# A decoder layer on eight cores: moving dBu and the softmax normalising to GpSimd, the scaling of k to ScalarE, taps and copies of pT to VectorE

## The edit

- GpSimd makes dBu of chunks 1 to 6 (each at the end of the attention step ahead of its scan), VectorE keeps chunks 0 and 7.
- GpSimd normalises the probabilities of the last two steps; ScalarE did.
- ScalarE scales k in every step; VectorE did from step 2 on. ScalarE no longer copies the first half of pT in steps 0 to 5, and takes both halves in steps 6 and 7.
- VectorE takes both halves of pT in steps 0 to 5, scans before it takes kT, and computes all eight taps of the convolution; ScalarE made four of them.
- VectorE scales the c_proj weights, at the end of its scans; ScalarE did.
- Sums of magnitudes, decays and the order at the end are moved, and the counts of warm matmuls change.

```diff
-FILL = (48, 24, 16, 14, 14, 8, 40)
+FILL = (18, 28, 14, 14, 14, 8, 40)
-CHUNKS_AT = [[], [], [0], [1], [2], [3]]
+CHUNKS_AT = [[], [], [0], [1], [2], [3], [4]]
...
 # GpSimd
+            def normalize_last():
+                for t in range(LT):
+                    pool.wait_ge(last_rsinv, t + 1)
+                    for j in range(REP):
+                        k = t * REP + j
+                        p = probs[:, (STEPS - 1) % 2, t, j]
+                        nc.gpsimd.tensor_scalar(p, p, rsinv[:, (STEPS - 1) % 2, k:k + 1], 1.0, ALU.mult, ALU.mult)\
+                            .then_inc(last_normed, 1)
+
+            for s in range(STEPS - 1):
                 normalize(s)
                 if s + 4 in SPLIT:
                     split_weights(s + 4)
-            add_y(3)
+                for k in CHUNKS_AT[s]:
+                    input_of(pool, k + 1)
+                    if s + 2 < STEPS:
+                        add_y(k)
+
             input_of(pool, LATE)
-            for k in range(4, CHUNKS):
-                add_y(k)
+            normalize_last()
+            add_y(4)
+            add_y(5)
+            add_y(LATE)
+            add_y(LATE + 1)
             sum_states(pool, 1)
...
 # ScalarE
             def norm(s):
                 take_qkv(s)
                 for t in range(LT):
                     squares(s, t)
                 inverse_norms(s)
+                scale_k(s)
...
             take_qkv(1)
+            take_qT(0)
             silu_magnitude(1)
...
-                take_pT(s - 1)
...
             take_last_kT()
-            sum_magnitudes(1, 1)
-            normalize(STEPS - 2)
+            decay(5)
 
             exponentials(STEPS - 1)
             take_pT(STEPS - 2)
-            normalize_last()
-            scale_weights(0)
+            decay(LATE)
+            sum_magnitudes(1, 0)
             take_late_attn()
-            decay(LATE)
-            take_pT(STEPS - 1, range(2))
             decay(LATE + 1)
+            sum_magnitudes(1, 1)
+            take_pT(STEPS - 1)
+            scale_up_weights()
             for j in range(REP):
                 act.wait_ge(last_pv, j + 1)
                 nc.scalar.activation(attnT[:, HEADS - REP + j], PD[:, j, 0:L], ACT.Copy)\
                     .then_inc(last_attn, 1)
             round_weights(0)
-            scale_weights(1)
...
 # VectorE, all taps
+            def add_tap(i, k):
+
+                src = PC[:, i, k:k + L]
+                if k == 0:
+                    nc.vector.tensor_scalar(conv[:, i], src, cw_sb[:, i, 0:1], cb_sb[:, i:i + 1], ALU.mult, ALU.add)\
+                        .then_inc(tap_added[i], 1)
+                else:
+                    dve.wait_ge(tap_added[i], k)
+                    nc.vector.scalar_tensor_tensor(conv[:, i], src, cw_sb[:, i, k:k + 1], conv[:, i],
+                                                   ALU.mult, ALU.add).then_inc(tap_added[i], 1)
...
+            def scale_down_weights():
+
+                dve.wait_ge(winv_ready, 2)
+                nc.vector.tensor_scalar(pr_sb, pr_sb, winv[:, 1:2], ROUND, ALU.mult, ALU.add).then_inc(w_scaled[1], 1)
...
                 row_max(s)
-                if s > 0:
-                    take_k(s + 1)
+                if s == 3:
+                    output_of(0)
...
-                if s >= 2:
-                    input_of(dve, CHUNKS_AT[s][0])
-                take_kT(s + 1)
-                if s == STEPS - 3:
-                    magnitude_of(0)
...
+                if s == 2:
+                    input_of(dve, 0)
                 if s > 2:
                     scan(CHUNKS_AT[s][0])
+                take_kT(s + 1)
...
                 if s == 2:
+                    scan(CHUNKS_AT[s][0])
                     take_qkv(s + 2)
-                    scan(CHUNKS_AT[s][0])
...
             row_max(STEPS - 2)
-            take_k(STEPS - 1)
             take_pT(STEPS - 3)
-            input_of(dve, 4)
             scan(4)
             invert_sums(STEPS - 2)
             take_attn(STEPS - 3)
+            output_of(4)
 
             row_max(STEPS - 1)
-            output_of(4)
             invert_last_sums(0)
-            take_pT(STEPS - 2)
+            magnitude_of(0)
             invert_last_sums(1)
-            input_of(dve, 5)
             scan(5)
             input_of(dve, LATE + 1)
             output_of(5)
             scan(LATE)
-            magnitude_of(1)
             output_of(LATE)
             scan(LATE + 1)
             output_of(LATE + 1)
+            magnitude_of(1)
+            scale_down_weights()
...
+            sum_states(dve, 0)
             for t in range(LT):
                 dve.wait_ge(wo_done, t + 1)
                 moments(0, t, x1p)
-            sum_states(dve, 0)
```

More of the change, by code:

```diff
@@ L147, in decoder_layer @@
         attnT = sb("attnT", [P, HEADS, L])
-        taps = probs[:, 0].rearrange("p t j l -> p (t j) l")
         x1 = sb("x1", [P, LT, HID])
@@ L221, in decoder_layer @@
         in_done = sem("in_done")
-        tap_added = sem("tap_added")
+        tap_added = [sem(f"tap{i}_added") for i in range(DC)]
         silu_abs = sem("silu_abs")
@@ L245, in decoder_layer @@
         dA_ready = sem("dA_ready")
-        dBu_ready = sem("dBu_ready")
-        late_dBu_ready = sem("late_dBu_ready")
+        dBu_ready = [sem(f"dBu{b}_ready") for b in range(2)]
         prod_ready = sem("prod_ready")
@@ L259, in decoder_layer @@
         first_split = sem("first_split")
-        tap_ready = sem("tap_ready")
-        half_conv = sem("half_conv")
         ssq_ready = sem("ssq_ready")
@@ L342, in input_of @@
                               b_all[:, q * SN:(q + 1) * SN], ALU.mult)\
-                .then_inc(late_dBu_ready if k == LATE else dBu_ready, 1)
+                .then_inc(dBu_ready[k % 2], 1)
         def sum_states(eng, i):
@@ L469, in add_y @@
                         .then_inc(y_added, 1)
-            for s in range(STEPS - 2):
-                for k in CHUNKS_AT[s - 1] if s >= 1 else []:
-                    add_y(k)
+            def normalize_last():
[7 more added lines that the diff above has]
+            for s in range(STEPS - 1):
                 normalize(s)
@@ L509, in inverse_norms, with scale_k @@
                 nc.scalar.activation(rinv[:, s % 2], lnr[:, s % 2], ACT.Exp, scale=-0.5).then_inc(rinv_ready, 1)
+            def scale_k(s):
+                act.wait_ge(rinv_ready, s + 1)
+                for t in range(LT):
+                    r = t * (REP + 1) + REP
+                    k = qkv[:, s % 3, t, REP * HD:(REP + 1) * HD]
+                    last = nc.scalar.activation(k, k, ACT.Copy, scale=rinv[:, s % 2, r:r + 1])
+                last.then_inc(k_norm_ready, 1)
             def norm(s):
@@ L524, in take_last_kT @@
                 nc.scalar.activation(kT[:, :], PB[:, 1, 0:L], ACT.Copy, scale=wqk[:, 0:1]).then_inc(kT_ready, 1)
[L526 to L540, removed]
             def take_late_attn():
@@ L547, in take_late_attn, with take_pT @@
                                      ACT.Copy).then_inc(attn_ready, 1)
-            def take_pT(s, halves_of=(0,)):
+            def take_pT(s):
                 act.wait_ge(pT_done, s + 1)
-                for c in halves_of:
+                for c in range(LT):
                     nc.scalar.activation(pT[:, c], probsT(s, c), ACT.Copy).then_inc((pT_half0, pT_half1)[c], 1)
@@ L591, in sum_magnitudes, with scale_up_weights, round_weights @@
                     .then_inc(abs_ready, 1)
[L593 to L597, removed]
+            def scale_up_weights():
+                act.wait_ge(winv_ready, 1)
+                nc.scalar.activation(fc_sb, fc_sb, ACT.Copy, bias=ROUND, scale=winv[:, 0:1]).then_inc(w_scaled[0], 1)
+            def round_weights(k):
+                act.wait_ge(w_scaled[k], 1)
+                nc.scalar.activation((w1r, w2q)[k], (fc_sb, pr_sb)[k], ACT.Copy, bias=-ROUND)\
+                    .then_inc(w_rounded[k], 1)
             act.wait_ge(xT_in, 16)
             nc.scalar.activation(xT_parts[0][:, :, :], xT_sb[:, :, :], ACT.Copy).then_inc(x_split, 1)
[L603 to L608, removed]
             act.wait_ge(w_in[WHOLE], 16)
@@ L613, in silu_magnitude @@
             def silu_magnitude(i):
-                act.wait_ge((tap_added, half_conv)[i], (TAPS, TAPS - 1)[i])
+                act.wait_ge(tap_added[i], TAPS)
                 nc.scalar.activation(sig[:, i], conv[:, i], ACT.Abs).then_inc(silu_abs, 1)
[L617 to L623, removed]
             squares(0, 0)
@@ L634, in _ @@
                 nc.scalar.activation(sig[:, i], sig[:, i], ACT.Exp, scale=-1.0).then_inc(silu_exp, 1)
-            take_qT(0)
             for i in range(DC):
@@ L658, in _ @@
             inverse_norms(2)
+            scale_k(2)
             act.wait_ge(sp_abs, DC)
@@ L683, in _ @@
                     sum_magnitudes(0, 0)
-                    sum_magnitudes(0, 1)
                 if s == STEPS - 3:
                     decay(4)
-                    decay(5)
```

(43 more changed lines are left out.)

## What the kernel has to compute

```
# 1. attention: 16 heads of 128, 8 kv heads
q = rms_norm(x @ Wq.T, q_norm_w); k = rms_norm(x @ Wk.T, k_norm_w); v = x @ Wv.T
scores = q @ k^T * HEAD_DIM**-0.5
scores[(col >= L - 128) & (col <= row)] = -inf
x = layernorm(x + (softmax(scores) @ v) @ Wo.T)
# 2. selective state space layer on ctx (B, L, 128), gated by x; 256 channels, 16 states
u = silu(causal_conv(ctx @ in_proj.T, 4 taps) + conv_b)
dt_low, Bm, Cm = split(u @ x_proj.T)
dt = softplus(dt_low @ dt_proj.T + dt_b); A = -exp(A_log)
for each token: state = state * exp(dt * A) + (dt * u) * Bm;  y = sum_n state * Cm
x = layernorm(x + (y + D * u) * silu(x))
# 3. feed-forward with ternary weights (256 -> 1024 -> 256)
w = scale * clip(round(w / scale), -1, 1), scale = mean(abs(w))
h = relu(x @ w1)**2, rounded to 255 steps of its row maximum
x = layernorm(x + h @ w2)
```

## Baseline

| | before |
|---|---|
| time, median | 125.57 us |
| the profiled execution's own time | 125.16 us |
| its span, slowest core | 123.4 us (cores: 121.9 to 123.4) |
| TensorE (PE) busy | 110.2 us, 89% |
| VectorE (DVE) busy | 92.9 us, 75% |
| ScalarE (ACT) busy | 96.2 us, 78% |
| GpSimd (POOL) busy | 39.1 us, 32% |
| granted TensorE clock, by core | 0.989 to 1.0 |

### Its profile

How to read it: one execution, slowest core, us unless ns; L and a number is a source line. 1 busy time by engine, 2 the same in 40 slices (tenths; PEclk the granted TensorE clock), 3 DMA queues, 4 the chain that set the end, 5 groups by cost and what they waited for, 6 DMA issues and landing times. The chain is left out here.

```text
span 123.4 us, 2081 instructions; the slowest of 8 cores (121.9 to 123.4 us)
## 1 busy us (share of the span) xinstructions
PE 110.2 (89%) x682; PEld 79.1 (64%) x682; DVE 92.9 (75%) x163; ACT 96.2 (78%) x300; POOL 39.1 (32%) x53
## 2 busy tenths in 40 slices
PE   6968997999599999699999998899999999999940
PEld 6854574568468675456557546667868989875820
DVE  0044995854998989998995898297599989976841
ACT  4064959999998989896999979997799579971711
POOL 5200796039452050024047009006400943400000
PEclk9999999999999999999999999999999999999995
DMA  5798296506698899605004005000000000000001
GB/s 109 163 293 263 56 328 187 163 8 146 96 317 226 183 295 404 266 29 169 4 0 170 0 5 162 8 0 0 0 8 0 3 0 0 5 3 0 0 0 43
DMA packets 3835, 12.69 MB, mean 103 GB/s; under 512 B 456, under 2 KB 880, under 8 KB 3696
## 3 DMA queue, kind: packets, MB, share of 16 engines
q1 hardware_dynamic: 3824, 12.55, 34.4%
HBM read 12.40 MB, written 0.16 MB: 102 GB/s over the span
## 5 line engine op out<-in xcount | busy, mean ns | idle before, releaser
L458 POOL TENSOR_SCALAR probs<-probs,rsinv 128x256 f32<-128x256 f32 x24 | 13.0, 560 | 37.9 <-DVE rsinv L955 37.9
L859 DVE TENSOR_TENSOR_SCAN st<-dA,dBu 128x1024 f32<-128x1024 f32 x8 | 19.1, 2393 | 0.6 <-ACT dA L580 0.4
L1163 PE MATMUL PC<-kT,qT 128*128 128x256 f32 x64 | 18.0, 403 | 1.0 <-ACT qT L519 0.9
L565 ACT ACTIVATE probs<-PC,nbias,rinv 128x256 f32<-128x256 f32 x32 | 17.6, 562 | 1.3 <-DVE nbias L830 0.7
L1114 PE MATMUL PD<-warm 128*128 128x128 bf16 x238 | 16.1, 231 | 1.2 <-DVE warm L763 1.0
L1114 PEld LDWEIGHTS PD<-warm 128*128 128x128 bf16 x238 | 15.2, 104 | 2.1 <-DVE warm L763 1.0
L1123 PE MATMUL PA<-w_sb,xT_sb 128*128 128x512 f32 x32 | 15.0, 595 | 1.6 <-DMA w_sb<-in_w_qkvT 1.6
L499 ACT ACTIVATE square<-qkv 128x128 bf16<-128x128 f32 x48 | 14.3, 303 | 1.9 <-DVE qkv L772 1.7
L1222 PE MATMUL PA<-wo_sb,attnT 128*128 128x256 f32 x64 | 15.1, 381 | 0.0
L580 ACT ACTIVATE dA<-dt,A 128x255 f32<-128x255 f32 x32 | 13.7, 507 | 0.8 <-DVE st L859 0.8
L1163 PEld LDWEIGHTS PC<-kT,qT 128*128 128x128 f32 x64 | 10.1, 190 | 6.4 <-issue 1.4
(11 more groups left out here) (161 smaller groups left out, 208.2 us busy)
## 6 DMA issues: line engine op xcount, KB each, us to landing
w_sb<-in_w_qkvT SPq DMA_DIRECT2D x8, 512.0 KB, 6.5
b_all<-b_scratch SPq DMA_DIRECT2D x4, 512.0 KB, 10.6
wo_sb<-in_w_oT SPq DMA_DIRECT2D x1, 2048.0 KB, 19.1
c_all<-c_scratch SPq DMA_DIRECT2D x4, 256.0 KB, 10.7
w_sb<-in_c_fc SPq DMA_DIRECT2D x2, 512.0 KB, 12.1
w_sb<-in_c_projT SPq DMA_DIRECT2D x2, 512.0 KB, 4.3
xT_sb<-in_xT SPq DMA_DIRECT2D x1, 256.0 KB, 5.5
x_sb<-in_x SPq DMA_DIRECT2D x1, 256.0 KB, 19.1
```

The costliest lines, as they stand in the source:

```text
L458: last = nc.gpsimd.tensor_scalar(probs[:, s % 2, t, j], probs[:, s % 2, t, j], rsinv[:, s % 2, t * REP + j:t * REP + j + 1], 1.0, ALU.mult ...
L565: last = nc.scalar.activation(probs[:, s % 2, t, j], PC[:, t, j * L:(j + 1) * L], ACT.Exp, bias=nbias[:, s % 2, k:k + 1], scale=rinv[:, s ...
L859: nc.vector.tensor_tensor_scan(st[:, :, :].rearrange("p n l -> p (n l)"), dA[:, k % 2].rearrange("p n l -> p (n l)"), dBu[:, k % 2].rearra ...
L1163: nc.tensor.matmul(PC[:, t, j * L:(j + 1) * L], qT[:, j * L + t * P:j * L + (t + 1) * P], kT[:, :], start=True, stop=False)
```

## Measured

The kernel now needs 1.4% more time.

The changed kernel takes 127.5 us (median of the executions compared; 127.61 of all), against 125.49 for the kernel before: a ratio of 1.014, 95% interval 1.011 to 1.018. By that ratio it is slower by 1.4%; the two medians differ by 2.0 us. The forecast was 122.9 us. (The rows of the kernel before are of its slowest core, core 3.)

A forecast was written before the change was run, and what follows sets the result against it. From about 48 us TensorE's work was taken to set the time; 125.6 less 2.2 (TensorE's gaps) less 0.5 (VectorE's lag at the end) gave 122.9 us, range 121.0 to 125.0.

The forecast's parts named there:

- waits on k and on qT: TensorE's gaps before the transposes of q and k and for qT; 2.2 of 4.4 us of gaps counted as removed.
- the three waits named: TensorE's gaps of 1.26 and 1.00 us before the transposes of q and k, and 0.92 us for the first pair's qT.
- the lag of VectorE behind TensorE at the end: From the last output projection (102.5) to VectorE's moments (103.7): 1.2 us, of which 0.5 us was counted as gain.
- The scaling of c_proj: Work that VectorE gains from the change, put at about 1.1 us.
- the last normalising on GpSimd: GpSimd's last normalising of the probabilities: should end near 91 us, while TensorE needs it at 96.0.
- The strongest objection in the prediction: GpSimd's dBu (2.36 us) excludes VectorE's scans; TensorE waits 0.9 us or more in four stages; end near 129 us; chance 0.05.

## Review

### Why the prediction was wrong

**The gain in TensorE's program came out, in part by luck.** The forecast counted 2.2 us for waits on k and on qT that the change removes. TensorE finished the last output projection at 100.2 us instead of 102.1 on the median core, 2.0 us sooner. But the three waits named lost more (0.92, 1.26 and 1.00 us became 0, 0.38 and 0), and two waits that the forecast did not have came in near 46 to 50 us (0.96 and 0.69 us). Together TensorE's waits fell by 1.6 us; where the other 0.4 us come from was not followed up.

**The step that failed is the lag of VectorE behind TensorE at the end.** From the end of the output projection to the first moments it was 1.1 us before (the forecast read 1.2), and the forecast had it shrink by 0.5 us because VectorE's scans could begin sooner. The scans did begin sooner, by more than the 2 us expected: the scan of chunk 5 at 87.3 instead of 90.9 us on the median core, the last one at 96.8 instead of 99.5. But the lag grew to 4.2 us (104.4 less 100.2). That is the main cause of the outcome: what the change put between VectorE's last scan and the moments, 3.8 us. With the scaling of c_proj back on ScalarE and the state sum back behind the moments, the moments started at 101.0 us, and with TensorE's pauses bridged as well the kernel took 123.84 us, 0.985 of the kernel before (0.980 to 0.990). So the rest of the change is a gain, and this part, with the clock that it cost, turned it into a loss.

Three terms were mis-sized or left out:

- The scaling of c_proj was put at 1.1 us and measured 2.12. With it alone back on ScalarE the moments came 1.4 us earlier. GpSimd's addition of 128x512 began 0.23 us before it and ended 1.03 us after its start; the remaining 1.09 us is the size that the forecast had. That the surplus is waiting is read from these times, not tested by itself.
- The state sum, moved from behind the moments to ahead of them, was in the diff and not in the sum. It costs 0.94 + 0.43 us there, and saves nothing behind: VectorE then stands idle 1.28 us, waiting for ScalarE's gate. With it behind the moments again the moments came a further 1.9 us earlier.
- Of the last normalising on GpSimd the forecast asked only whether it would be done before TensorE needs it. It was: it ended at 91.3 us, and TensorE transposed at 93.2. What it pushed back was GpSimd's additions, and with them VectorE's product of chunk 6, which waited 1.17 us. With the normalising alone back on ScalarE the moments came 1.2 us earlier, and the ratio to the kernel before was 1.001 (0.996 to 1.006) instead of 1.014.

**The clock was left out altogether.** TensorE became early and VectorE did not, and the fill behind the output projection was cut from 48 to 18 warm matmuls. So TensorE paused 4.25 us on all eight cores, the granted clock fell from 1.00 to 0.50 (1.2 GHz), the 42 warm matmuls queued behind the pause took 3.8 to 4.7 us instead of 2.5, and the next real matmuls stood behind them. With 88 warm matmuls in that place and nothing else changed, the kernel took 126.2 us instead of 127.5, and its ratio to the kernel before was 1.006 (1.003 to 1.009) instead of 1.014. The remaining 0.6% is the later moments. By the Trainium skill, "TensorE: Matmul & The Clock Gate", section "What's actually happening", a throttled clock is the default and activity releases it; the traces agree, with 1.00 through the join on all eight cores of the kernel with 88 warm matmuls, and 0.50 behind the pause without them.

**The strongest objection in the prediction was the right mechanism in another place.** It had GpSimd's dBu holding up VectorE's scans in the attention steps, and gave that little. It was little there: the scans of chunks 1 to 4 took 2.27 or 2.28 us each. GpSimd's dBu of chunks 2 to 4 fell mostly on VectorE's row maximum, read from PSUM, which took 1.23 us beside it as it does alone. A product beside GpSimd's dBu, though, took 2.22 us instead of 0.68, and GpSimd's normalising beside the first scan 3.87 us instead of 1.84; these two made the 1.65 us of waits near 46 to 50 us. Beside the dBu of chunks 5 and 6 the product of chunk 4 took 2.84 us, ending as the next scores were ready, so it cost at most 0.1 us. At the end, where the chain of scans runs with hardly a pause, the same exclusion cost more. By the Trainium skill, "SBUF — State Buffer", section "🔬 SBUF: two separate sides", VectorE and GpSimd share a pair of ports that one of them holds for a whole instruction while the other is fully blocked, where the VectorE operation has two inputs in SBUF or uses both pairs of ports. The trace agrees: a GpSimd addition that takes 1.26 us by itself takes 3.31 us beside a scan of 2.29 us.

### What to carry to other kernels

When work is moved off one engine, follow the engine that ends last through to the join and list everything the diff puts ahead of it there, small sums and weight scalings too; an operation counted as free because its own consumer is late may still delay its neighbours in the queue. An operation on GpSimd can cost VectorE time even if its result is early (a product took 2.22 us instead of 0.68 beside one), so ask which VectorE operation it will run beside. And when TensorE is made faster ahead of a join that stays put, its fill has to grow by what was gained: here the missing fill cost 1.0 to 1.3 us. An operation moved off the engine that ends last must also be out of the way where it lands: with the scaling of c_proj back on ScalarE and the moments 3.3 us earlier, ScalarE came to them 0.8 us late.

### What the runs showed of the hardware that was not expected

Pauses of TensorE well under the 4.25 us of the changed kernel also lost the clock, but not on every core. With a pause of 2.8 to 2.9 us (the scaling of c_proj on ScalarE) the 42 warm matmuls behind it took 2.52 us on three cores and 3.5 to 4.1 us on five; with one of 2.65 us (the last normalising on ScalarE) again three and five. With 0.8 us (the state sum back behind the moments as well) no core of the profiled execution lost it. In the kernel with the scaling on ScalarE the cores that kept the clock needed 5.58 us from the first to the second moments, and the others about 6.3. Since the slowest core is the time, one core that loses its clock is enough to pay.

GpSimd and VectorE operations that hold each other up settle into taking turns: scan, addition, product. In the changed kernel and in every experiment the last product took 1.58 us or so instead of the 0.68 of an undisturbed one, even with the normalising gone.
